# Attention over the 64 selected tokens: two head groups stacked on 128 partitions, against two groups in sequence

**Trace summary.** One profiled execution on the slowest core, in us unless ns is written; L12 is line 12 of the kernel. 1 busy time (PEld: TensorE's weight loads), 2 busy tenths in 40 slices (PEclk: granted clock), 3 DMA queues, 4 the chain that ended last, 5 costly groups with the idle time before them and its releaser, 6 DMA issues.

```text
span 333.3 us, 5931 instructions; the slowest of 8 cores (329.4 to 333.3 us)
## 1 busy us (share of the span) xinstructions
PE 309.7 (93%) x2354; PEld 176.7 (53%) x2354; DVE 191.5 (57%) x514; ACT 150.4 (45%) x259; POOL 42.1 (13%) x103
## 2 busy tenths in 40 slices
PE   6999999999899988889899999999989999999996
PEld 4777688377674454223335634446533222867673
DVE  0645745486576768676742467643578740356843
ACT  2413163265344373566875344223745686231140
POOL 8100001300000007243342000000030000000000
PEclk9979999999999999799999999999999999999979
DMA  6999019300063035700000300000453000000000
GB/s 138 324 312 275 3 52 271 121 22 4 4 189 119 2 81 137 163 0 1 2 1 2 126 0 0 2 0 1 92 131 95 0 2 1 0 2 0 3 0 31
DMA packets 14510, 22.56 MB, mean 68 GB/s; under 512 B 3815, under 2 KB 12105, under 8 KB 13770
## 3 DMA queue, kind: packets, MB, share of 16 engines
q1 hardware_dynamic: 14192, 22.04, 23.6%
q10 hardware_dynamic: 290, 0.14, 0.2%
HBM read 18.77 MB, written 4.46 MB: 70 GB/s over the span
## 4 chain that ended last, share of the span: by engine, by line
PE 70%; DVE 17%; ACT 6%; issue 4%; DMA 1%; POOL 1%; DVEq 0%; ACTq 0%; POOLq 0%
PE banks L1435 10%; PE banks L400 9%; PE banks L1395 4%; PE banks L420 3%; DVE banks L1591 3%; PE banks L1415 3%; PE banks L424 2%; PE banks L1673 2%; PE banks L1674 2%; DVE small L1594 2%; DMA const<-in_const 1%; ACT rstd L437 1%; PE banks L597 1%; PE banks L1127 1%; PE banks L571 1%
## 5 line engine op out<-in xcount | busy, mean ns | idle before, releaser
L400 PE MATMUL banks<-zerosb_wide,zerosb 128*128 128x256 bf16 x444 | 63.6, 285 | 1.7 <-POOL zerosb_wide L2439 1.3
L400 PEld LDWEIGHTS banks<-zerosb_wide,zerosb 128*128 128x128 bf16 x444 | 43.5, 103 | 17.7 <-issue 7.0
L1505 ACT ACTIVATE wide<-banks 128x1024 f32<-128x1024 f32 (+3 forms) x48 | 38.5, 811 | 10.2 <-PE banks L1415 9.3
L1435 PE MATMUL banks<-wide 128*64 128x512 f32 (+3 forms) x192 | 41.4, 521 | 0.0
L1591 DVE CUSTOM_DVE_ANT_0 banks<-banks,const 128x128 f32<-128x128 f32 (+3 forms) x64 | 30.3, 515 | 13.4 <-PE banks L1395 12.7
L1395 PE MATMUL banks<-tiles 128*128 128x512 bf16 (+4 forms) x96 | 27.1, 333 | 5.8 <-DVE small L1591 3.9
L1594 DVE TENSOR_REDUCE small<-banks 128x1 f32<-128x512 f32 x32 | 20.4, 685 | 5.5 <-PE banks L1395 5.3
L1395 PEld LDWEIGHTS banks<-tiles 64*128 64x128 bf16 (+1 forms) x96 | 7.8, 94 | 29.4 <-DVE small L1591 13.5
L1415 PE MATMUL banks<-tiles 128*128 128x512 bf16 (+4 forms) x96 | 22.2, 330 | 0.8 <-ACT tiles L1516 0.7
L434 ACT ACTIVATE sq<-banks 128x256 f32<-128x256 f32 x18 | 6.9, 385 | 30.9 <-PE banks L420 30.6
L1435 PEld LDWEIGHTS banks<-wide 128*64 128x64 f32 x192 | 10.1, 136 | 14.1 <-issue 10.5
(11 more groups left out here) (484 smaller groups left out, 557.4 us busy)
## 6 DMA issues: line engine op xcount, KB each, us to landing
tiles<-image SPq DMA_DIRECT2D x20, 128.0 KB, 3.9
f<-in_L_ffn_f SPq DMA_DIRECT2D x1, 2048.0 KB, 15.9
f<-in_f_down SPq DMA_DIRECT2D x1, 2048.0 KB, 21.5
turned<-in_f_turned SPq DMA_DIRECT2D x1, 1728.0 KB, 9.3
wide<-in_wmod SPq DMA_DIRECT2D x1, 1152.0 KB, 9.3
f<-in_stack_const SPq DMA_DIRECT2D x1, 1152.0 KB, 11.7
wide<-in_mask SPq DMA_DIRECT2D x1, 1024.0 KB, 6.3
image<-tiles SPq DMA_DIRECT2D x4, 192.0 KB, 3.3
```

The costliest lines, as they stand in the source:

```text
L400: nc.tensor.matmul(ps[place["bank"]][:, 0:256], zerosb[:], zerosb_wide[:], start=True, stop=True)
L1435: i = nc.tensor.matmul(ps[PV_BANK][64 * half:64 * half + 64, o:T], values[:, c:c + 64], exps[:, ring(v).start + half, o:T], start=v % (ste ...
L1505: nc.scalar.activation(exps[:, ring(t), o:T], banks[:, t_banks(t), o:T], ACT.Exp).then_inc(sem("att_exp"), 1)
```

**Timings so far.**

- median of 3 runs: 334.25 us (334.01 to 336.0)
- profiled execution, its time: 335.02 us
- span of the profiled core (core 5, the slowest): 333.3 us
- spans of the 8 cores: 329.4 to 333.3 us
- mean granted TensorE clock, core 5 / the others: 0.985 / 0.988 to 0.994
- busy: PE / DVE / ACT / POOL: 93% / 57% / 45% / 13%
- share of the chain that ended last: PE / DVE / ACT: 70% / 17% / 6%

**Task.**

```python
def _L3_ffn_ref(x, ...):
    ...
        hn = rmsnorm(x_sel, ln1)

        def heads(t):
            return t.reshape(b, kc, H, hd).transpose(0, 2, 1, 3)
        q = rope(heads(hn @ wq), pos_sel)
        kk = rope(heads(hn @ wk), pos_sel)
        v = heads(hn @ wv)
        sc = jnp.einsum('bhqd,bhkd->bhqk', q, kk) / np.sqrt(hd).astype(np.float32)
        sc = sc + m_sel[:, None]
        a = jax.nn.softmax(sc, axis=-1)
        o = jnp.einsum('bhqk,bhkd->bhqd', a, v).transpose(0, 2, 1, 3).reshape(b, kc, d) @ wo
        x1 = x_sel + o
        x2 = x1 + jax.nn.gelu(rmsnorm(x1, ln2) @ w1) @ w2
        proc = x2 * w_sel[..., None]
    ...
```

**Modification.** The score matmul of head group g now takes 64 query columns and writes partitions 64g to 64g+63 of one bank. One pass of scale-and-mask, maximum, subtraction and exponential over a 128x512 tile then covers both groups. Four transposes (two each in two banks) replace eight; ScalarE copies the first bank and VectorE the second, 256 columns each. The value product has 8 matmuls (4 steps of 2 groups) that write 64 partitions each, and the normalised output lies by group on the partitions, 64 columns wide. After its transpose the output projection is two accumulating matmuls of depth 64, with the weight loaded as [64, 2, 128]. Residual, norm and transposes behind it take 64 rows or columns. The row sums now come after VectorE's copy, the count compare after the normalising multiply, and the 11 fillers of "f3 7 1" are no longer issued.

```diff
--- before
+++ after
@@ -176,7 +176,7 @@
     "f1_ab": 4, "f1_sp": 4, "f1_sc": 4, "f1_in": 4, "f1_a": 4, "f1_th": 4, "f1_hid": 4,
     "a2_parts": 2, "a3_parts": 2, "a2_vc": 4, "a3_vc": 4,
     "f2_g": 8, "f2_th": 8, "f2_aw": 8, "f2_sum": 4, "f2_wd": 4, "f2_z": 2, "f2_zc": 2, "f2_in": 2,
-    "f3_w": 2, "f3_cmp": 4, "f3_s": 2, "f3_p": 2, "f3_smx": 2, "f3_qk": 2, "f3_vbd": 3, "f3_pt": 2, "f3_ptc": 2, "x_done": 2,
+    "f3_w": 2, "f3_cmp": 4, "f3_qk": 2, "f3_vbd": 3, "f3_pt": 2, "x_done": 2,
 }
 
 
@@ -199,8 +199,8 @@
     "f2_vector": ["f2_sm", "f2_rows", "f2_keep", "f2_in"],
     "f3_tensor": ["f3_w", "f3_ht", "f3_rank", "f3_xs", "f3_hott", "f3_hnt", "f3_qkv", "f3_m1", "f3_rot", "f3_msel",
                   "f3_s", "f3_cnt", "f3_pt", "f3_o", "f3_ont", "f3_wo", "f3_h2t", "f3_u", "f3_d", "f3_back"],
-    "f3_scalar": ["f3_htc", "f3_log1", "f3_rt1", "f3_hottc", "f3_qkvc", "f3_m1c", "f3_p", "f3_ptc", "f3_ontc", "f3_log2", "f3_rt2", "f3_g"],
-    "f3_vector": ["f3_rope", "f3_eq", "f3_cmp", "f3_hot", "f3_ms1", "f3_hn", "f3_hntc", "f3_cge", "f3_ro", "f3_qk", "f3_smx", "f3_on", "f3_ms2", "f3_h2",
+    "f3_scalar": ["f3_htc", "f3_log1", "f3_rt1", "f3_hottc", "f3_qkvc", "f3_m1c", "f3_p", "f3_ptcA", "f3_ontc", "f3_log2", "f3_rt2", "f3_g"],
+    "f3_vector": ["f3_rope", "f3_eq", "f3_cmp", "f3_hot", "f3_ms1", "f3_hn", "f3_hntc", "f3_cge", "f3_ro", "f3_qk", "f3_smx", "f3_ptcD", "f3_on", "f3_ms2", "f3_h2",
                   "f3_h2tc", "f3_proc", "x_done"],
 }
 
@@ -313,7 +313,7 @@
         wv3 = sb("wv3", [128, 128])
         router_bc = sb("router_bc", [128, 128])
         wqkv4 = sb("wqkv4", [128, 384])
-        wo4 = sb("wo4", [128, 128])
+        wo4 = sb("wo4", [64, 2, 128])
         w14 = sb("w14", [128, 512])
         w24 = sb("w24", [128, 4, 128])
         rope = sb("rope", [128, NT, 8])
@@ -1871,19 +1871,19 @@
 
         R = slice(0, 2 * KS)
         xs, x1, x2n, proc = selm[R, 0:128], selm[R, 128:256], selm[R, 256:384], selm[R, 384:512]
-        msel, osel = u[7][R, 0:64], u[7][R, 128:256]
+        msel, osel, by_group = u[7][R, 0:64], u[7][R, 128:256], u[7][:, 256:320]
         narrow = u[8]
         qkv4 = u[9]
         cs, wsel, ssq = small2[R, 172:180], small2[R, 180:181], small2[R, 181:184]
-        smx, ssum, srec = small2[R, 184:200], small2[R, 200:216], small2[R, 216:232]
-        s4 = wide2[R, 8:10].rearrange("p a b -> p (a b)")
+        smx, ssum, srec = small2[:, 184:192], small2[:, 200:208], small2[:, 216:224]
+        s4 = wide2[:, 8]
         q4, pT = wide2[:, 10], wide2[:, 4:6]
         RS8 = 1.0 / np.sqrt(8.0)
 
         def hot_i(i):
             return hot[:, 128 * i:128 * i + 128]
 
-        SCORES = (4, 3)
+        S = slice(0, KS)
         key_heads = wide2[:, 0:2]
         value_pairs = u[10][:, 0:128].rearrange("p (n e d) -> p n e d", e=2, d=HD4)
 
@@ -1950,37 +1950,42 @@
             warm("f3 6")
             for g in range(2):
                 pe.wait_ge(sem("f3_qk"), at("f3_qk", g + 1))
-                nc.tensor.matmul(ps[SCORES[g]][:], q4[:, 0:128], key_heads[:, g], start=True, stop=True).then_inc(sem("f3_s"), 1)
+                i = nc.tensor.matmul(ps[4][64 * g:64 * g + 64, :], q4[:, 0:64], key_heads[:, g], start=True, stop=True, tile_position=(0, 64 * g))
+            i.then_inc(sem("f3_s"), 1)
 
             pe.wait_ge(sem("f3_cge"), at("f3_cge"))
             for t in range(NT):
                 i = nc.tensor.matmul(ps[2][:], onesb[:], cge[:, t, :], start=(t == 0), stop=(t == NT - 1))
             i.then_inc(sem("f3_cnt"), 1)
-            for n in range(8):
-                if n % 4 == 0:
-                    warm(f"f3 7 {n // 4}")
-                    pe.wait_ge(sem("f3_p"), at("f3_p", n // 4 + 1))
-                i = nc.tensor.transpose(ps[(5, 4)[n // 4]][:, 128 * (n % 4):128 * (n % 4) + 128], s4[:, 128 * n:128 * n + 128], ident)
-                if n % 4 == 3:
+            warm("f3 7 0")
+            pe.wait_ge(sem("f3_p"), at("f3_p"))
+            for n in range(4):
+                i = nc.tensor.transpose(ps[(5, 3)[n // 2]][:, 128 * (n % 2):128 * (n % 2) + 128], s4[:, 128 * n:128 * n + 128], ident)
+                if n % 2 == 1:
                     i.then_inc(sem("f3_pt"), 1)
 
             pe.wait_ge(sem("f3_vbd"), at("f3_vbd"))
-            for pair in range(H4 // 2):
-                if pair % 4 == 0:
+            for n in range(4):
+                if n == 0:
                     warm("f3 8")
-                    pe.wait_ge(sem("f3_ptc"), at("f3_ptc", pair // 4 + 1))
-                i = nc.tensor.matmul(ps[7][R, 16 * pair:16 * pair + 16], pT[:, pair // 4, 128 * (pair % 4):128 * (pair % 4) + 128],
-                                     value_pairs[:, pair].rearrange("p e d -> p (e d)"), start=True, stop=True)
+                    pe.wait_ge(sem("f3_ptcA"), at("f3_ptcA"))
+                if n == 2:
+                    pe.wait_ge(sem("f3_ptcD"), at("f3_ptcD"))
+                for g in range(2):
+                    i = nc.tensor.matmul(ps[7][64 * g:64 * g + 64, 16 * n:16 * n + 16], pT[:, n // 2, 128 * (n % 2) + 64 * g:128 * (n % 2) + 64 * g + 64],
+                                         value_pairs[:, 4 * g + n].rearrange("p e d -> p (e d)"), start=True, stop=True, tile_position=(0, 64 * g))
             i.then_inc(sem("f3_o"), 1)
             warm("f3 9")
             pe.wait_ge(sem("f3_on"), at("f3_on"))
-            nc.tensor.transpose(ps[6][:, 0:128], osel, ident).then_inc(sem("f3_ont"), 1)
+            nc.tensor.transpose(ps[6][0:64, 0:128], by_group, ident).then_inc(sem("f3_ont"), 1)
             warm("f3 10")
             pe.wait_ge(sem("f3_ontc"), at("f3_ontc"))
-            nc.tensor.matmul(ps[5][:, 0:128], narrow[:, 0:128], wo4[:], start=True, stop=True).then_inc(sem("f3_wo"), 1)
+            for g in range(2):
+                i = nc.tensor.matmul(ps[5][S, 0:128], narrow[0:64, 64 * g:64 * g + 64], wo4[:, g, :], start=(g == 0), stop=(g == 1))
+            i.then_inc(sem("f3_wo"), 1)
             warm("f3 11")
             pe.wait_ge(sem("f3_h2"), at("f3_h2"))
-            nc.tensor.transpose(ps[4][:, 0:128], x2n, ident).then_inc(sem("f3_h2t"), 1)
+            nc.tensor.transpose(ps[4][:, 0:64], x2n[S], ident[0:64, 0:64]).then_inc(sem("f3_h2t"), 1)
             warm("f3 12")
             pe.wait_ge(sem("f3_h2tc"), at("f3_h2tc"))
             for f in range(4):
@@ -2009,19 +2014,17 @@
             nc.scalar.activation(qkv4[:, 0:384], ps[4][:, 0:384], ACT.Copy).then_inc(sem("f3_qkvc"), 1)
             act.wait_ge(sem("f3_m1"), at("f3_m1"))
             nc.scalar.activation(m1[:], ps[5][:], ACT.Copy).then_inc(sem("f3_m1c"), 1)
-            for g in range(2):
-                act.wait_ge(sem("f3_smx"), at("f3_smx", g + 1))
-                nc.scalar.activation(s4[:, 512 * g:512 * g + 512], s4[:, 512 * g:512 * g + 512], ACT.Exp).then_inc(sem("f3_p"), 1)
-            for n in range(2):
-                act.wait_ge(sem("f3_pt"), at("f3_pt", n + 1))
-                nc.scalar.activation(pT[:, n, :], ps[5 - n][:], ACT.Copy).then_inc(sem("f3_ptc"), 1)
+            act.wait_ge(sem("f3_smx"), at("f3_smx"))
+            nc.scalar.activation(s4, s4, ACT.Exp).then_inc(sem("f3_p"), 1)
+            act.wait_ge(sem("f3_pt"), at("f3_pt", 1))
+            nc.scalar.activation(pT[:, 0, 0:256], ps[5][:, 0:256], ACT.Copy).then_inc(sem("f3_ptcA"), 1)
             act.wait_ge(sem("f3_ont"), at("f3_ont"))
-            nc.scalar.activation(narrow[:, 0:128], ps[6][:, 0:128], ACT.Copy).then_inc(sem("f3_ontc"), 1)
+            nc.scalar.activation(narrow[0:64, 0:128], ps[6][0:64, 0:128], ACT.Copy).then_inc(sem("f3_ontc"), 1)
             log_exp_tables()
             act.wait_ge(sem("f3_ms2"), at("f3_ms2"))
-            nc.scalar.activation(ssq[:, 1:2], ssq[:, 0:1], ACT.Ln, bias=k("eps")[R, 2:3], scale=1.0 / C).then_inc(sem("f3_log2"), 1)
+            nc.scalar.activation(ssq[S, 1:2], ssq[S, 0:1], ACT.Ln, bias=k("eps")[S, 2:3], scale=1.0 / C).then_inc(sem("f3_log2"), 1)
             act.wait_ge(sem("f3_log2"), at("f3_log2"))
-            nc.scalar.activation(ssq[:, 2:3], ssq[:, 1:2], ACT.Exp, scale=-0.5).then_inc(sem("f3_rt2"), 1)
+            nc.scalar.activation(ssq[S, 2:3], ssq[S, 1:2], ACT.Exp, scale=-0.5).then_inc(sem("f3_rt2"), 1)
             gelu_tables()
             act.wait_ge(sem("f3_u"), at("f3_u"))
             nc.scalar.activation(u[11][:, 0:256], ps[7][:, 0:256], ACT.Gelu_apprx_tanh).then_inc(sem("f3_g"), 1)
@@ -2059,11 +2062,11 @@
             nc.vector.tensor_copy(cs, ps[6][R, 129:137]).then_inc(sem("vector2"), 1)
             dve.wait_ge(sem("vector2"), step("vector2"))
 
-            def rms(src, tmp, dst, mean_sq, root, name):
-                nc.vector.tensor_tensor_reduce(tmp, src, src, 1.0, 0.0, ALU.mult, ALU.add, accum_out=ssq[:, 0:1]).then_inc(sem(mean_sq), 1)
+            def rms(src, tmp, dst, mean_sq, root, name, rows=R):
+                nc.vector.tensor_tensor_reduce(tmp, src, src, 1.0, 0.0, ALU.mult, ALU.add, accum_out=ssq[rows, 0:1]).then_inc(sem(mean_sq), 1)
```

(44 more changed lines are left out.)

**After the run.** Run time went down by 0.97%.

The kernel after takes 331.58 us (median; 330.34 at the least) against 335.01 us for the kernel before in the same comparison: ratio 0.9903, 95% interval 0.988 to 0.9927, so 2.4 to 4.0 us less. One execution of each kernel took 350 us; it counts in these medians, while the ratio is that of the means of the other thirteen (331.58 and 334.83 us). In the profiled execution of the kernel after, the spans of the eight cores are 327.2 to 330.9 us.

A forecast was written before the change was run, and what follows sets the result against it. At the program's end, a single chain hopping between engines bounds the kernel. The exponential 1.3 us earlier, the multiply about 1.15, then +0.2 and -0.15 sum to about -1.1 us: 333.0 us expected, between 331.8 and 334.5.

The forecast's parts named there:

- The merged pass: Softmax of both head groups: one pass starts near 313.8, not 315.14; the exponential ends near 316.55, 1.3 us earlier.
- The value product: Behind the exponential: two transposes (0.35), half-width copy (0.45), sixteen passes, about 2.7 us against 2.55; multiply about 1.15 us earlier.
- narrow weight loads and overlapping halves: On PE: narrow weight loads or the two column halves overlapping would give up to 1 us more, outside the sum.
- Behind the multiply: Output projection as two half-depth products costs about 0.2 us; the 64-column transpose and its eviction return 0.15.
- The prediction's rival: PE idles 0.9 us before transposes; at 1.2 GHz they and value product grow up to 2.5 us, 335.8; slower: 0.03.

**Why the gain was larger than forecast.**

The main cause of the gain is the pass that is gone. With the pass taken apart again in the kernel after, and PE's pause filled so that its clock held, the last stage took 18.40 us instead of 16.63: 1.77 us of the 2.21 that the change took from that stage (18.84 to 16.63 us, measured from the transpose of the rotated queries to the last residual write, on cores whose clock held). The rest comes from PE, where half-width matmuls cost less and two halves of the array work at once: with all score and value matmuls sent to one half, the stage took 0.58 us more. The two parts add up to 2.35 and not to 2.21, since with two passes part of the scores' time is hidden.

The forecast had 1.1 us, 333.0 for the whole: 1.3 gained up to the end of the exponential, 0.15 given back up to the normalising multiply, 0.05 given back behind it. The stage gave 1.57, 0.56 and 0.08. So of the 1.1 us by which the stage's gain was forecast too small, 0.71 lie at the value product. (The forecast's totals are each 0.15 off its own terms: 334.25 less 1.1 is 333.15, not 333.0, and with the 2.5 us for a lowered clock on top 335.65, not 335.8.)

**The merged pass: right in mechanism, 0.27 us too small.** The prediction said that one pass starts when both scores are done, later than the first of the two did, and that the exponential still ends 1.3 us earlier. It started 0.48 us later than the first of the two and the exponential came 1.57 us earlier. Of this, 0.37 was not in the forecast: both score matmuls were taken to run one after the other (1.98 us), and they took 1.56. With both sent to the same 64 output partitions they took 1.93 us and the exponential came only 1.20 earlier, near the forecast 1.3. An operation of VectorE over 512 columns took 0.69 us on 128 partitions and 0.68 to 0.70 on 64: stacked on partitions that stood idle, the second group costs VectorE nothing.

**The value product: the step that failed.** The prediction kept sixteen passes at 1.85 us and so said that 0.15 us would be given back between exponential and normalising multiply. In fact this stretch became shorter, from 2.67 us (10.25 - 6.95 - 0.63) to 2.11 (8.12 - 5.38 - 0.63), although a copy of 0.39 us did come onto the chain. What stands ahead of the passes was even undersized: transposes, hand-overs and copy took 1.05 us from the exponential's end (316.97) to the first pass (318.02), where 0.80 was forecast. The term that failed is the passes' own: they took 0.65 us, not 1.85. They had started 111 ns apart with weights of 128 columns; with weights of 64 columns, all in one half, they start 58 ns apart, with two halves 29. The moving columns do not set this pace: the eight passes that turn the keys, with weights of 128 columns and 64 moving columns, took 1.00 us, 105 ns apart ((1.00 - 0.268) / 7), against 111 with 16. The pace goes by the weights' columns, of which half had given results that nothing read. The Trainium skill says so of the weight load in "TensorE: Matmul & The Clock Gate", section "Step-by-step: what each phase is for": its time scales with the column count, and the row count does not matter. The trace agrees, with 111 against 58 ns for the columns, and for the rows with 0.14 us for a load of 128 columns on 128 rows (the transpose behind the norm, before) as on 64 (after). Of the halves the Trainium skill says in "TensorEngine Tiling (Array Packing)", section "Key Properties", that different tiles can load weights and multiply in parallel. Here too the trace agrees, 58 to 29 ns.

The prediction had named both effects, narrow weight loads and overlapping halves, as up to 1 us on top, and left them out of the sum; that judgement cost the forecast most. At the value product the narrowing was worth more than the overlap: with all value matmuls in one half they took 1.08 us against 1.93 before, 0.85 less, and only 0.13 us more came from the second half on the chain. (That the 0.85 would be lost in full with wide weights in the kernel after is an estimate; no run had these.) In the kernel after the multiply waits for VectorE's row sums and reciprocal, not for PE, so a still faster product would bring nothing.

**Narrow weights were within reach before.** Narrowed alone in the kernel before, they shortened the stage by 0.3 us, a difference that the times don't resolve (ratio 0.9991, 0.9972 to 1.001): there the second transposed copy (0.60 us) held the product up.

**Behind the multiply: nearly nothing, as forecast.** The two half-depth projections take longer and the 64-column transposes less; together 0.08 us was gained (8.59 to 8.51), where 0.05 lost was forecast.

**The clock: the feared fall did not come.** The prediction's rival was that PE, idle before the transposes without its eleven fillers, would be granted 1.2 GHz. PE was idle for 0.91 us and the granted clock stayed at 1.00 up to its last matmul, on all eight cores; where it fell in the kernel after, on four cores, that was 17 us or more behind the transpose, with no PE work left. Filling the pause with seven more fillers left the stage at 16.62 to 16.63 us, and taking the eleven fillers out of the kernel before left its time (ratio 0.9998). The mechanism exists, only further out: with two passes and no extra fillers PE was idle for 2.56 us, the clock went to 0.50 on every core, and that kernel was slower than before (1.004, 1.0013 to 1.0067).

**From 2.2 to 3.3 us: mostly not the change.** The first comparison gave a ratio of 0.9903, the kernel after with seven more fillers 0.9933 and the one with reordered value matmuls 0.992, all with the same stage of 16.63 us. In us these are 3.3, 2.2 and 2.7; the last two come from one later comparison. The median core of the kernel before, over the runs of that later comparison, spans 330.55 us, that of the kernel after in the first one 328.3 us: 2.25 us apart, about the stage's 2.21. (They ran in different comparisons, so this is support and no proof.) The metric is the slowest core, and the kernel before varies by it: its median time was 333.7, 333.7 and 334.5 us in three later comparisons, with a median core of 330.55, 330.3 and 330.7 us but a slowest core of 331.9, 331.95 and 332.8. One lowering of the clock in the last stage cost 1.03 us (19.87 against 18.84, on core 5 before). That the first comparison caught more of these in the kernel before is what I take the last microsecond for; no run separates it. A part may belong to the change after all, which is not shown: in the profiled executions the clock fell during PE's work of the last stage on 4 of 24 cores with the old stage (the kernel before, without its eleven fillers, and with narrow weights) and on none of 32 with the new one (as it is, with more fillers, reordered, and in one half). The miss of the range (331.8 to 334.5) is in part this as well: the forecast started from 334.25 us for the kernel before, and that less the stage's 2.21 us is 332.0 us, inside the range.

**What to carry to other kernels.**

Before costing a merge of two half-empty tiles, look at what was wide for nothing: here VectorE and ScalarE took as long for 64 partitions as for 128 (0.69 and 0.63 us for 512 columns), so the work stacked on idle partitions was free, and PE's short matmuls, of 16 moving columns, went by the columns of their weights (111 ns apart with 128, 58 with 64) and twice as fast again with two halves of the array in use (29). Then ask which engine ends last behind the faster one; here the row sums took over after 0.65 us of an expected 1.85. When a forecast names an effect that the form of the new instructions makes certain, it belongs in the sum, not in the margin.

**What was not expected of the hardware.**

- Matmuls to two 64-column halves overlapped without strict alternation: ordered by halves 0,0,1,1,1,1,0,0 the sixteen passes still came 31 ns apart (29 alternating, 58 all in one half). How the engine arranges this is not shown.
- The two f32 score matmuls of 512 columns overlapped too, although the second was released about half a microsecond after the first: 1.56 us together, 1.93 in one half.
- An idle PE of 0.91 us left the clock alone on all cores. After 1.39 us (the kernel before without its eleven fillers) it went to 0.50 on three of eight, two to three microseconds later, and after 2.56 us on all eight, on five by the next matmuls and on three about 2 us later.
